# Target scores of a two-layer graph attention kept in DRAM as one row per head instead of one short record per node

**Profiler page.** How to read it: one execution, slowest core, us unless ns; L and a number is a source line. 1 busy time by engine, 2 the same in 40 slices (tenths; PEclk the granted TensorE clock), 3 DMA queues, 4 the chain that set the end, 5 groups by cost and what they waited for, 6 DMA issues and landing times. The chain is left out here.

```text
span 4478.2 us, 61845 instructions
## 1 busy us (share of the span) xinstructions
PE 2880.4 (64%) x11722; PEld 1813.1 (40%) x11722; DVE 2066.6 (46%) x6161; ACT 1638.0 (37%) x4965; POOL 2626.9 (59%) x2692
## 2 busy tenths in 40 slices
PE   2336666666644666676664899805767666673999
PEld 2223333333322333333333788702434344342666
DVE  4266776776725565565656112172232332323222
ACT  1223333333323444444440233203455554542233
POOL 1177777777717777777760455416777777770221
PEclk9767777787766777777776999957888888885999
DMA  5557677677724555555540666595555555552111
GB/s 161 149 115 130 120 121 129 121 121 124 125 73 128 136 140 137 141 136 140 136 122 23 203 218 222 185 275 135 144 149 143 148 144 148 145 143 61 49 56 55
DMA packets 365122, 599.14 MB, mean 134 GB/s; under 512 B 85628, under 2 KB 257706, under 8 KB 363658
## 3 DMA queue, kind: packets, MB, share of 16 engines
q0 software_dynamic: 132640, 374.21, 37.5%
q1 hardware_dynamic: 196106, 184.44, 13.7%
q10 hardware_dynamic: 36160, 38.56, 2.7%
HBM read 487.65 MB, written 109.30 MB: 133 GB/s over the span
## 5 line engine op out<-in xcount | busy, mean ns | idle before, releaser
L804 POOL DMA_INDIRECT walk_rows<-z_two_heads,walk_idx x784 | 786.7, 1003 | 297.3 <-issue 228.3
L804 POOL DMA_INDIRECT walk_rows<-z_one_head,walk_idx x784 | 762.3, 972 | 331.2 <-issue 230.8
L1929 POOL DMA_INDIRECT walk_rows<-h,walk_idx x784 | 746.5, 952 | 269.1 <-issue 236.3
L2074 PE MATMUL walk_ps_part<-walk_rows,walk_whot 128*80 128x257 f32 x1568 | 510.9, 465 | 321.8 <-DMA walk_rows<-h,walk_idx 257.8
L944 PE MATMUL walk_ps_part<-walk_rows,walk_whot 128*80 128x257 f32 x1568 | 540.4, 479 | 0.0
L944 PE MATMUL walk_ps_part<-walk_rows,walk_hot 128*80 128x258 f32 x1568 | 505.7, 453 | 0.0
L907 PE MATMUL walk_ps_row_scores<-keep_ident,walk_rows 128*32 128x128 f32 (+1 forms) x98 | 34.6, 353 | 711.6 <-DMA walk_rows<-z_two_heads,walk_idx 359.1
L2074 PEld LDWEIGHTS walk_ps_part<-walk_rows,walk_whot 128*80 128x80 f32 x1568 | 263.2, 183 | 500.4 <-issue 464.0
L944 PEld LDWEIGHTS walk_ps_part<-walk_rows,walk_whot 128*80 128x80 f32 x1568 | 261.8, 186 | 134.9 <-issue 96.2
L907 PEld LDWEIGHTS walk_ps_row_scores<-keep_ident,walk_rows 128*32 128x32 f32 (+1 forms) x98 | 9.8, 100 | 749.4 <-issue 748.8
L944 PEld LDWEIGHTS walk_ps_part<-walk_rows,walk_hot 128*80 128x80 f32 x1568 | 249.4, 175 | 113.1 <-issue 56.6
(11 more groups left out here) (376 smaller groups left out, 5146.0 us busy)
## 6 DMA issues: line engine op xcount, KB each, us to landing
exp_w<-in_ffn_W SPq DMA_DIRECT2D x108, 512.0 KB
agg<-walk_window ACTq DMA_DIRECT2D x198, 80.3 KB
walk_n_agg<-agg SPq DMA_DIRECT2D x104, 128.5 KB, 2.6
x<-walk_n_x SPq DMA_DIRECT2D x104, 128.0 KB, 3.2
h<-walk_n_h SPq DMA_DIRECT2D x104, 128.0 KB, 2.7
walk_rows<-z_two_heads,walk_idx POOLq DMA_INDIRECT x784, 3.4
walk_rows<-z_one_head,walk_idx POOLq DMA_INDIRECT x784, 3.1
comb_ya<-y_tokens POOLq DMA_DIRECT2D x28, 448.0 KB, 8.2
```

The lines of the kernel that those rows point to most:

```text
L804: pool.indirect_dma_start(out=Z[k // 2][:, k % 2 * GROUP_TILES + t, :], out_offset=None, in_=table, in_offset=bass.IndirectOffsetOnAxis(ap ...
L1929: pool.indirect_dma_start(out=Z[k // 2][:, k % 2 * GROUP_TILES + t, :], out_offset=None, in_=table, in_offset=bass.IndirectOffsetOnAxis(ap ...
L2074: last = pe.matmul(P[k % 2][0:WIN, 0:HW], S[k % HOTS][:, t, :], Z[k // 2][:, k % 2 * GROUP_TILES + t, :], start=t == 0, stop=t == GROUP_TI ...
```

**Old kernel.**

| what | before |
|---|---|
| time of the profiled execution | 4479.85 us |
| span of its trace | 4478.2 us |
| mean granted TensorE clock | 0.799 |
| TensorE busy | 2880.4 us (64%) |
| GpSimd busy | 2626.9 us (59%) |
| VectorE busy | 2066.6 us (46%) |
| ScalarE busy | 1638.0 us (37%) |
| DMA, first issues and last of the score stores in `rows1` | 81.5 to 176.6 us, 14 of them |
| the same in `walk1` | 279.4 to 1315.6 us, 52 of them |
| gathers of `walk1` | 207.2 to 1234.3 us, 784 of them |

**Task.**

```python
N, E = 6250, 100000                      # nodes, edges; edges sorted by target
def gat_layer(x, W, a_l, a_r, b, src, dst, num_nodes):
    heads, d = a_l.shape                 # layer 1: 2 heads of 128; layer 2: 1 head of 256
    z  = (x @ W).reshape(num_nodes, heads, d)
    el = einsum('nhd,hd->nh', z, a_l)    # score of a node as source
    er = einsum('nhd,hd->nh', z, a_r)    # score of a node as target
    e  = leaky_relu(el[src] + er[dst], 0.2)
    m  = segment_max(e, dst);  ex = exp(e - m[dst])
    alpha = ex / segment_sum(ex, dst)[dst]
    return segment_sum(z[src] * alpha, dst) + b
h = relu(gat_layer(layernorm(x), W1, al1, ar1, b1, ...))
x = x + gat_layer(h, W2, al2, ar2, b2, ...)
# then a gated mixture of experts, a mean aggregation with its own products, a second mixture
```

**Change tried.** The two score tables get the head as their outer dimension and the node as their inner one. In `rows1` the scores of all fourteen chunks stay in one tile, are transposed once at the end by TensorE (56 columns by 2 heads become 112 rows of 112 nodes), copied once and stored with one transfer per head; the loop's second store is gone. In `SecondRows` two further products per tile, with the score column as the stationary side, give the 128 target scores as one row on one partition; ScalarE copies it and the store writes one row of 128 numbers. In the walks VectorE reads a window of scores with stride one, and copies the score of a window's first node head by head.

```diff
--- before.py
+++ after.py
@@ -349,6 +349,7 @@
         self.h = [ph.sb(f"n_h{k}", [TILE, D]) for k in range(2)]
         self.hT = ph.sb("n_hT", [128, HALVES, TILE])
         self.z = [ph.sb(f"n_z{k}", [TILE, D + 3]) for k in range(2)]
+        self.er_row = [ph.sb(f"n_er{k}", [1, TILE]) for k in range(2)]
         self.psT, self.psZ = ph.ps("n_t", [128, 512]), ph.ps("n_z", [TILE, 512])
         self.agg_in = [ph.sem(f"n_agg_in{k}") for k in range(2)]
         self.landed = [ph.sem(f"n_landed{k}") for k in range(2)]
@@ -377,7 +378,7 @@
         sp.wait_ge(self.z_copied1, v + 2)
         sp.sem_inc(self.tick, 1)
         sp.dma_start(self.table[bass.ds(row, TILE), :], self.z[k][:, :]).then_inc(self.landed[k], 16)
-        sp.dma_start(self.erd[bass.ds(row, TILE), :], self.z[k][:, D + 2:D + 3]).then_inc(self.landed[k], 16)
+        sp.dma_start(self.erd[:, bass.ds(row, TILE)], self.er_row[k][:, :]).then_inc(self.landed[k], 16)
 
     def finish_sp(self, sp, turns):
         for k in range(2):
@@ -401,6 +402,7 @@
     def copy_out(self, act, v, k, turn):
         act.wait_ge(self.z_done1, v + 2)
         act.wait_ge(self.landed[k], turn * 32 + 32)
+        act.activation(self.er_row[k][:, :], self.psZ[0:1, 512 - TILE:512], ACT.Copy)
         act.activation(self.z[k][:, 0:D], self.psZ[:, 0:D], ACT.Copy)
         act.activation(self.z[k][:, D + 1:D + 3], self.psZ[:, D:D + 2], ACT.Copy).then_inc(self.z_copied1, 1)
 
@@ -420,7 +422,10 @@
         pe.wait_ge(self.hT_ready1, v + 2)
         pe.wait_ge(self.z_copied1, v + 1)
         for hf in range(HALVES):
-            last = pe.matmul(self.psZ[:, 0:D + 2], self.hT[:, hf, :], self.Waug[:, hf, :], start=hf == 0, stop=hf == HALVES - 1)
+            pe.matmul(self.psZ[:, 0:D + 2], self.hT[:, hf, :], self.Waug[:, hf, :], start=hf == 0, stop=hf == HALVES - 1)
+        for hf in range(HALVES):
+            last = pe.matmul(self.psZ[0:1, 512 - TILE:512], self.Waug[:, hf, D + 1:D + 2], self.hT[:, hf, :],
+                             start=hf == 0, stop=hf == HALVES - 1)
         last.then_inc(self.z_done1, 1)
 
     def start_dve(self, dve):
@@ -680,7 +685,7 @@
     RW, AW = H * HS, H * HW
     ROWS, PT, CT1 = H * PAIR_TILES, PAIR_TILES, PAIR_TILES + 1
     ident = keep["ident"]
-    er_line = dram["er2" if H == 2 else "er1"].rearrange("(o n) h -> o (n h)", o=1)
+    er_line = dram["er2" if H == 2 else "er1"].rearrange("(o h) n -> o (h n)", o=1)
     agg = dram["agg"]
     with Phase(nc, name) as ph:
         Z = [ph.sb(f"rows{k}", [128, PT, RW]) for k in range(UNROLL // 2)]
@@ -1013,10 +1018,11 @@
 
                 wide = [128, GROUP_TILES, WIN]
                 if j == 0:
-                    dve.tensor_copy(er[:, :, PT], erA[:, bass.ds(n0 * H, H)])
-                window = erA[:, bass.ds(n0 * H, WIN * H)].rearrange("p (n h) -> p n h", h=H)
+                    for h in range(H):
+                        dve.tensor_copy(er[:, h, PT:PT + 1], erA[:, bass.ds(n0 + h * NA, 1)])
                 for h in range(H):
-                    dve.tensor_tensor(picked[:, :, :], S0[k % HOTS][:, :, :], window[:, :, h].unsqueeze(1).to_broadcast(wide), ALU.mult)
+                    window = erA[:, bass.ds(n0 + h * NA, WIN)]
+                    dve.tensor_tensor(picked[:, :, :], S0[k % HOTS][:, :, :], window.unsqueeze(1).to_broadcast(wide), ALU.mult)
                     dve.drain()
                     dve.tensor_reduce(er[:, h, j * GROUP_TILES:(j + 1) * GROUP_TILES], picked[:, :, :], axis=AX.X, op=ALU.add)
                     dve.drain()
@@ -1205,8 +1211,9 @@
         prod = ph.sb("prod", [128, HALVES, 2, D])
         hT = [ph.sb(f"hT{k}", [128, HALVES, CH]) for k in range(2)]
         z = [ph.sb(f"z{k}", [NT, CT, RW]) for k in range(2)]
-        parts = [ph.sb(f"parts{k}", [NT, CT, H]) for k in range(2)]
-        zero = ph.sb("zero", [WIN, H])
+        parts = ph.sb("parts", [NT, H, CHUNKS * CT])
+        er_rows = ph.sb("er_rows", [H * CHUNKS * CT, NT])
+        zero = ph.sb("zero", [H, WIN])
         x = [ph.sb(f"x{k}", [NT, CT, D]) for k in range(2)]
         h = [ph.sb(f"h{k}", [NT, CT, D]) for k in range(2)]
         stats = ph.sb("stats", [NT, CT, 6])
@@ -1214,6 +1221,8 @@
         rstd = ph.sb("rstd", [NT, CT])
         psT = [ph.ps(f"t{k}", [128, 512]) for k in range(HALVES)]
         psZ = [ph.ps(f"z{k}", [NT, 512]) for k in range(CT)]
+        psE = ph.ps("er", [H * CHUNKS * CT, 512])
+        er_turned, er_copied, er_landed = (ph.sem(n) for n in ("er_turned", "er_copied", "er_landed"))
         names = ("w_in x_in0 x_in1 augmented var_ready std_ready h_used2 tr_ready tr_used1 hT_ready z_tiles8 "
                  "z_copied4 er_done h_ready stored2 store0 store1 zeros tick ptick ones_set")
         sems = {n: ph.sem(n) for n in names.split()}
@@ -1240,15 +1249,19 @@
                     sp.wait_ge(er_done, c + 1)
                     sp.sem_inc(tick, 1)
                     sp.dma_start(chunk_rows(table, c), z[k][:, :, :]).then_inc(store[k], 16)
-                    sp.dma_start(chunk_rows(erd, c), parts[k][:, :, :]).then_inc(store[k], 16)
-                    sp.wait_ge(store[k], i * 32 + 32)
+                    sp.wait_ge(store[k], i * 16 + 16)
                     sp.sem_inc(stored2, 1)
+            sp.wait_ge(er_copied, 1)
+            for hd in range(H):
+                sp.dma_start(erd[hd:hd + 1, 0:NP].rearrange("o (c n) -> (o c) n", n=NT),
+                             er_rows[hd * CHUNKS * CT:(hd + 1) * CHUNKS * CT, :]).then_inc(er_landed, 16)
+            sp.wait_ge(er_landed, 16 * H)
 
         @block.gpsimd
         def _(pool):
             pool.memset(zero[:, :], 0.0)
             pool.drain()
-            pool.dma_start(erd[NP:NA, :], zero[:, :]).then_inc(zeros, 16)
+            pool.dma_start(erd[:, NP:NA], zero[:, :]).then_inc(zeros, 16)
             for k in range(2):
                 for hd in range(H):
                     pool.memset(z[k][:, :, hd * HS + HW - 1:hd * HS + HW], 1.0)
@@ -1291,6 +1304,8 @@
                     act.activation(row[:, :, HW:HS], psZ[t][:, D:AW].rearrange("p (c h) -> p h c", h=H), ACT.Copy) \
                        .then_inc(z_copied4, 1)
             pipeline(act, (std, 1), (tail, 0), (head, 1))
+            act.wait_ge(er_turned, 1)
+            act.activation(er_rows[:, :], psE[:, 0:NT], ACT.Copy).then_inc(er_copied, 1)
 
         @block.tensor
         def _(pe):
@@ -1313,6 +1328,8 @@
                                          start=hf == 0, stop=hf == HALVES - 1)
                     last.then_inc(z_tiles8, 1)
             pipeline(pe, (products, 0), (head, 1))
+            pe.wait_ge(er_done, CHUNKS)
+            pe.transpose(psE[:, 0:NT], parts[:, :, :].rearrange("p h c -> p (h c)"), ident[0:NT, 0:NT]).then_inc(er_turned, 1)
 
         @block.vector
         def _(dve):
@@ -1339,8 +1356,8 @@
             def split(c, k, used):
 
                 dve.wait_ge(z_copied4, c * CT + 2 * CT)
-                er = z[k][:, :, :].rearrange("p t (h w) -> p t h w", w=HS)[:, :, :, HS - 1]
-                dve.tensor_copy(parts[k][:, :, :], er)
+                er = z[k][:, :, :].rearrange("p t (h w) -> p h t w", w=HS)[:, :, :, HS - 1]
+                dve.tensor_copy(parts[:, :, bass.ds(c * CT, CT)], er)
                 dve.drain().then_inc(er_done, 1)
 
             pipeline(dve, (normed, 1), (split, 0))
@@ -2533,8 +2550,8 @@
         "n0f": scratch("step_n0f", [1, STEP_TAB]), "reset1": scratch("seg_reset", [STEP_TAB * GROUP_TILES, TILE + 1]),
         "reset2": scratch("seg_reset_twice", [2 * STEP_TAB * GROUP_TILES, TILE + 1]),
         "rr": scratch("tile_reset", [STEP_TAB // 2, 8 * GROUP_TILES]),
-        "z2": scratch("z_two_heads", [NP, AGG_W + 4]), "er2": scratch("er_two_heads", [NA, 2]),
-        "z1": scratch("z_one_head", [NODE_ROWS, D + 3]), "er1": scratch("er_one_head", [NODE_ROWS, 1]),
+        "z2": scratch("z_two_heads", [NP, AGG_W + 4]), "er2": scratch("er_two_heads", [2, NA]),
+        "z1": scratch("z_one_head", [NODE_ROWS, D + 3]), "er1": scratch("er_one_head", [1, NODE_ROWS]),
         "agg": scratch("agg", [NODE_ROWS + WIN, AGG_W]),
         "x1": scratch("x1", [NODE_ROWS, D]), "x2": scratch("x2", [NODE_ROWS, D]), "h2": scratch("h2", [NODE_ROWS, D + 1]),
         "h": scratch("h", [NODE_ROWS, D]), "ys": scratch("y_tokens", [2 * NP + SLOTS + 512, D]),
```

**Predicted.** The prediction took store waits and then products or loads to bound `rows1`, GpSimd's gathers the body of `walk1`, and store landings its end. Its terms, 12 - 1 + 4.5 + 7, about 22 us less, gave 4449 us, range 4428 to 4464.

**Effect.** The edit saved 1.1% of the run time.

The changed kernel took 4426.94 us (median of four runs, 4416.0 to 4438.07), the one before 4474.66 us on the same chip (with a fourth run; the first three gave the 4471.54 named at the start): a ratio of 0.9894, 95% interval 0.9866 to 0.9921, 47.7 us less. It was timed a second time beside the kernel before: 4430.58 against 4492.12 us, ratio 0.9855 (0.9836 to 0.9874), 61.5 us less.

What follows compares the result with a forecast made beforehand.

Steps and rivals of the forecast that it cites:

- 11 us forecast: First phase, `rows1`: 12 us saved in the loop, less 1 us net for the work after the last chunk.
- the step on the remaining limit: Loop of `rows1`: without the store, products, transposes and copies or loads and normalising limit a chunk, saving about 0.9 us each.
- SyncE's wait for the records' store: Loop of `rows1`: SyncE waits 5.7 us a chunk for eight-byte records; a comparable contiguous store alone was waited for 2.5 us.
- a ring of loads and normalising: Loop of `rows1`: possible next limit once the records' store leaves the path, put near 6.5 us a chunk.
- the forecast's 0.9: Loop of `rows1`: about 0.9 us saved per chunk, 12 us in all.
- The closing transpose, copy and stores: After the last chunk of `rows1`: final transpose, copy and two stores, with the shorter last landing, cost 1 us net.
- the gathers are paced by GpSimd, so nothing: Body of `walk1`: gathers run back to back on GpSimd, 1.0 us busy and 0.3 us issue each; no change.
- the added products, row copy and small copies fit into idle time: Body of `walk1`: the added work, under 1.5 us per pair of groups of some 21 us, costs nothing.
- 11.5 us forecast: Tail of `walk1`: 4.5 us from the last store's landing plus some 7 us from shorter queues.
- the last store's landing: End of `walk1`: the four-byte store was waited for 7.0 us; one row lands in about 2.5, saving 4.5 us.
- loads queued behind such stores: End of `walk1`: a load behind such a store was used 8.0 us later; shorter queues give some 7 us.
- The strongest way to the other side: `walk1`: row buffers released 0.5 us later in 49 pairs, 25 us more, about 4485 us; slower by over 0.2%: chance 0.04.

Runs made afterwards that it cites:

- a second kernel with the same walk: The kernel before, with the eight-byte records of `rows1` issued from a tile never reused and waited for only at the phase's end: 4491.36 us, ratio 0.9996.
- the two halves of the change: The kernel before with only `rows1` changed (including the stride-one reads): 4457.60 us, ratio 0.9914; with only `SecondRows` changed: 4443.97 us, ratio 0.9885.

**Why the forecast had the right sign and less than half the size.**

The main cause: the kernel before wrote its target scores as records of 4 and 8 bytes side by side, and while such neighbours land they hold up the other transfers on the DMA engines. It accounts for two of three stages, some 43 us of the 58 that the traces show there: 22.9 us in the first phase and 20.0 in the tail of the first walk. Put back into the changed kernel as a store that nobody reads, the 4-byte records cost 27.3 us when side by side and nothing measurable 512 bytes apart (4462.16 against 4434.91 us, the changed kernel at 4430.58 in another set of runs); about a thousand gather packets of 2 to 9 us appear in the trace with them and none without. The third stage, the 14.9 us of the walk's body, is for the greater part another cause. The kernel went from 4474.66 to 4426.94 us, ratio 0.9894 (0.9866 to 0.9921); beside each other a second time, 4492.12 to 4430.58 us. The forecast was 4449 us, with 4428 to 4464 as its range: 22 us of gain, where 48 and 62 were measured.

**The first phase: 11 us forecast, 22.9 measured; the step on the remaining limit failed.** The forecast said that SyncE's wait for the records' store was what cost, and that behind it stood a ring of loads and normalising at about 6.5 us a chunk. The wait was real (5.7 us a chunk), but it was not what cost: with the records still written and no longer waited for, the kernel took 4491.36 us against 4492.12. The load of x then took 8.5 us to land and held VectorE, and the table's store was waited for 5.7 us as before. Without the records the load lands in 5.3 us instead of 7.8, and the loop went from 95.2 to 75.2 us in 13 steps, 7.3 to 5.8 us a chunk. The 6.5 us stood on no row, and the loads that were to be the next limit were themselves swollen by the thing to be removed. (7.3 less 6.5 is 0.8 us a chunk and not the forecast's 0.9, which is about 1 us in all.) The clock helped: groups of products of 5.3 to 5.5 us beside those of 3.75 were gone, 7.3 us of TensorE's time in the loop. The closing transpose, copy and stores, forecast at 1 us net, did not show: from the last table store to the next phase's first load it took 8.3 us before and 8.0 after.

**The body of the first walk: nothing forecast, 14.9 us measured; the step "the gathers are paced by GpSimd, so nothing" failed.** That the added products, row copy and small copies fit into idle time was right: without the two products the kernel took 4432.56 us, its walk's body was no shorter and its tail 3 us shorter. But the pace was not fixed. Of the 14.9 us, 12.2 are GpSimd's busy time: the mean gather went from 1003 to 988 ns. The change also turned the reads of the score window from stride two to stride one, and with only the stride put back the mean was 1003 ns again and the body 1023.8 us instead of 1012. The forecast had no term for the stride; VectorE's own row is the same with either (825 and 822 ns), and the price stood in GpSimd's. It is small against the scatter (982 to 995 ns in ten traces at stride one, 995 to 1015 in four at stride two). The other 2.7 us are GpSimd's idle time, which fell from 241.4 us (248.9 in a second kernel with the same walk) to 238.7. That went with the change in the node tiles, but not with the records: put back side by side into the changed kernel they held the engines 64.5% of the time and left it at 238.7 us. Its cause stays open, and so does why the two halves of the change bring 34.5 and 48.2 us alone and 61.5 together.

**The tail of the first walk: 11.5 us forecast, 20.0 measured; mechanism right, size too small.** The forecast counted the last store's landing (7.0 us, forecast 2.5, measured 1.0) and 7 us for loads queued behind such stores. The loads behaved so: one was used 8.0 us after its issue before and 2.1 us after. What it left out is the stores of the windows on ScalarE's queue, which the node tiles wait for as well: in the tail SyncE waited for them 23.2 us before and 6.9 after. With the 4-byte records added again side by side that wait was 23.3 us and the tail 94.9, and with the same records apart 5.6 and 72.7.

**The strongest way to the other side** (the added work delays the release of row buffers by 0.5 us a pair, 25 us) did not come: the run without the products gained nothing in the body.

The measured median lies one microsecond below the range, and the second measurement, at 61.5 us of gain, further out. Two of the three misses have one cause: small writes were priced as one transfer and its wait, and not as a load on all others. The third is a side effect of the change that had no term.

**What to carry to other kernels.**

Stores of a few bytes per node into adjacent places should be turned into rows on the chip first, or be spread: 4 bytes every 512 bytes cost nothing measurable here, and 8 bytes every 512 bytes some 3 us over 14 stores of 448. A transpose, or two small products, and one contiguous store were cheaper by far; the products cost 3 us. When tiny writes are to go, don't take the other transfers' durations from the old trace: compare the DMA share and the bytes in a stretch, because a higher share for the same bytes (62.1% against 40.6% here) says that packets stand. Then ask whether that stage waits for them: the body of this walk hardly did, its tail and the first phase did. And after such a change look at what waits for a transfer queued behind a big one: moving 0.5 MB of weights ahead of a 6.5 MB broadcast started the gathers 16 us earlier, and the kernel with both changes took 4414.96 us, 0.9793 of the one before.

**What the runs showed of the hardware that was not expected.**

- 128 stores of 4 bytes are not slow as such. Side by side they made SyncE wait 7.0 us for the last one, 512 bytes apart 0.8 us; 64-byte records side by side cost nothing that could be measured. Their own packets show 9 ns in both cases.
- The cost fell on packets of another queue: the mean of a gather's packet was 401 ns with such stores in flight and 258 without, while its median was 162 and 174 ns. Few packets stood for long: about 1,000 of 25,000 lasted over 2 us (up to 7.6 to 9.4 us in the four traces with records side by side in this stage, none in the ten others), within 12 us after the start of such a store.
- A read at stride two on VectorE left VectorE's instruction at 825 ns, while the gathers on GpSimd took 995 to 1015 ns in the mean of four traces, against 982 to 995 ns in ten with stride one.
